# Top-two gates taken from a tanh instead of a softmax, a second buffer for the gelu values, and one expert's down product in float32

## The chip, the cores and the metric

The program runs on all 8 cores of one Trainium2 chip. Each core works on its own 256 of the 2048 tokens, with the same instructions; no core waits for another. The metric is the time of one execution in device microseconds, that of the slowest core. Three executions of the kernel before took 220.19, 220.74 and 221.34 us (median 220.74). The execution that the profiler recorded took 219.23 us.

## The reference, cut to what matters

A gated recurrence runs over the 1024 positions of each of two sequences (the program finds its states by repeated passes, in a loop of which one round runs here). Its 256-wide states `h` go into a mixture of 14 experts, of which the kernel computes all 14 for every token:

```python
logits = x @ gate_w.T
probs = jax.nn.softmax(logits, axis=-1)
top2_p, top2_i = jax.lax.top_k(probs, 2)
w = top2_p / jnp.maximum(top2_p.sum(-1, keepdims=True), 1e-10)
hh = jax.nn.gelu(jnp.einsum('nd,edf->nef', x, w1) + b1, approximate=False)
all_out = jnp.einsum('nef,efd->ned', hh, w2) + b2
moe_out = w[:, 0:1] * all_out[n, top2_i[:, 0]] + w[:, 1:2] * all_out[n, top2_i[:, 1]]
result = jnp.clip(x + moe_out, -100.0, 100.0)
```

A channel mixing and a feed-forward layer with weights and activations rounded to integers follow. With two experts chosen, the softmax's other terms cancel in `w`: the shares of the best and the second depend on the difference of their two logits alone.

## The kernel before

The order of every engine's work is written out by hand; engines meet only through named semaphores. Three parts follow one another: the recurrence (to about 110 us of the span, the last 58 us of it in the loop body), the 14 experts (to about 195 us), and the last layer. All that the change touches lies in the first microseconds of the expert part, apart from one weight split at the loop's start.

**Products in two halves.** A float32 operand `v` is split into a float16 `hi` and a float16 `lo = v - hi`; a product is then hi*hi + hi*lo + lo*hi. ScalarE (ACT) writes the hi halves and VectorE (DVE) subtracts to get the lo halves. The weights of an expert have a first part (w1, 256x512) and a second part (w2, 512x256), and `w_split_sb` holds the split weights of two experts at a time. `early_split(0..3)` (L843, in the loop) and `high(e, which)` (L938) make hi; `low_after(0..3)` (L1305) and `low(e, which)` (L1457) make lo. Numbers 0 and 1 of the early ones are w1 and w2 of expert 0, 2 and 3 those of expert 1.

**An expert on four engines.** TensorE (PE) does `up(e, half)` twice (L620: 12 matmuls of 128x256 each time), ACT does `hidden(e)`: per half two gelus from PSUM (L948) and a copy to float16, `hid_hi` (L953); DVE does `hidden_low(e)`, `hid_lo = hid - hid_hi` (L1453); PE does `down(e)`, 16 matmuls on `hid_hi` (L635) and 8 on `hid_lo` (L640); DVE adds gate times product into `acc` (`accumulate`, L1521). There is one buffer `hid` of gelu values, so the gelus of expert e wait for `hidden_low(e-1)` (semaphore `hid_made`). The last expert is different: `last_down` multiplies the float32 gelu values with the float32 w2, 8 matmuls (L653), with no split.

**The order on PE** is up(0), up(1), down(0), up(2), down(1), `turn_gates` (transposes of the gates, L660), first half of up(3), `base` (gates times b2, plus the states, L666 and L668), second half of up(3), down(2), up(4), down(3), and so on. `down(e)` waits for the low half of w2, for the hi and the lo gelu values, and for `accumulate(e-2)`.

**The order on DVE** after the loop is: `low_after(1)`; the logits out of PSUM (L1462), their maximum (L1463) and the difference to it (L1464), on which ACT's exp waits; `low_after(3)`; `hidden_low(0)`; 21 small operations on 128x28 or 128x2 values that lead to `gate` and `gate_dn` (L1468 to L1492), each of them waiting for the one before (`chained`), with `low(2, 0)` among them; `hidden_low(1)`; `low(3, 0)`; then for each expert from 1 on `hidden_low(e+1)`, `low(e+1, 1)`, `low(e+3, 0)` and `accumulate(e)`. At e = 1 the base is copied from PSUM into `acc` before experts 0 and 1 are added.

**The order on ACT** after the loop is: table load for exp (L956), exp (L958), table load for gelu (L959), hidden(0), high(2, 0), hidden(1), high(3, 0), hidden(2), the copy of the turned gates (L975), high(2, 1), high(4, 0), hidden(3), and so on.

**DMA.** SyncE (SP) asks for the last layer's 3 MB of weights at the loop's end, then waits for `hid_made` 2 and asks for the weights of experts 8 and 9, which take the places of experts 0 and 1; each later expert waits for a low half. GpSimd (POOL) waits for `gate_made` and then makes three products for the last layer (L327, L328).

## Time and profile before

| what | value |
|---|---|
| median of three executions | 220.74 us |
| the profiled execution | 219.23 us |
| span of its slowest core (core 2) | 217.7 us |
| spans of all cores | 213.8 to 217.7 us |
| busy in core 2: PE, DVE, ACT | 175.6, 171.1, 153.9 us |
| DMA moved | 22.75 MB |

The span runs from a core's first to its last instruction; the rest of the execution's time, 1.5 us, lies outside it. A row of a timeline gives the start, the busy time, the engine, the line and the operation of one instruction or of a run of equal ones; in brackets stands how long the engine had been idle before it, and what released it. Matmuls overlap: the end of a PE row is modelled, and the next row can begin some 0.15 us ahead of it.

### The profile page before, as it was taken

To read this page: it belongs to the slowest core of one execution; us is meant where nothing else is said; L and a number is where in the kernel's file an instruction comes from. 1 tells how busy PE (TensorE), PEld (TensorE's weight loads), DVE (VectorE), ACT (ScalarE), POOL (GpSimd) and SP (SyncE) were. 2 spreads that over 40 slices of the span, in tenths; PEclk is the share of its full clock that TensorE was granted. 3 is DMA by queue.
4 is the path that set the end of the run, shared out by engine and by line. 5 is a ranking of instruction groups with operands and counts; after the bars stand their busy time and mean duration, and the time that the engine had idled before them with its cause. 6 is when DMAs were issued, how large, how long until landed. Compare 5 with 4: busy or idle time off the path is not lost.

```text
span 217.7 us, 4428 instructions; the slowest of 8 cores (213.8 to 217.7 us)
## 1 busy us (share of the span) xinstructions
PE 175.6 (81%) x1345; PEld 137.5 (63%) x1345; DVE 171.1 (79%) x322; ACT 153.9 (71%) x289; POOL 9.4 (4%) x24
## 2 busy tenths in 40 slices
PE   0256987996998599675998869999999999994844
PEld 0236774665876388332786747888888888872322
DVE  0352988999878899999854659799999999865493
ACT  2034897886687887858778465899888799955561
POOL 5000000000000000000000070021000000000000
PEclk9999999999999999999699996999999999999788
DMA  4999994000195000000039329545400000000001
GB/s 115 255 312 323 284 309 178 0 3 2 39 316 226 0 5 2 0 3 0 0 104 324 157 84 345 176 175 205 179 5 0 0 3 0 3 0 2 2 0 48
DMA packets 4802, 22.75 MB, mean 104 GB/s; under 512 B 926, under 2 KB 1324, under 8 KB 2604
## 3 DMA queue, kind: packets, MB, share of 16 engines
q1 hardware_dynamic: 4636, 22.47, 31.4%
q8 instruction: 11, 0.18, 0.3%
q14 instruction: 11, 0.09, 0.2%
q10 hardware_dynamic: 144, 0.01, 0.0%
HBM read 22.21 MB, written 0.26 MB: 103 GB/s over the span
## 4 chain that ended last, share of the span: by engine, by line
PE 52%; DVE 17%; issue 12%; ACT 11%; DMA 3%; DVEq 1%; PEld 0%; ACTq 0%; PEldq 0%
PE bank L350 15%; PE bank L620 14%; PE bank L635 9%; PE bank L640 5%; ACT room L813 4%; DMA small<-in_small 3%; PE bank L345 2%; PE bank L446 2%; DVE room L1242 1%; DVE room L1272 1%; PE bank L432 1%; PE bank L716 1%; DVE room L1582 1%; ACT room L770 1%; ACT pre_room L780 1%
## 5 line engine op out<-in xcount | busy, mean ns | idle before, releaser
L350 PE MATMUL bank<-parts 128*128 128x256 f16 x216 | 31.2, 301 | 5.3 <-ACT parts L754 2.6
L620 PE MATMUL bank<-hT_hi,w_split_sb 128*128 128x256 f16 x224 | 34.5, 278 | 1.0 <-DVE w_split_sb L1457 1.0
L813 ACT ACTIVATE room<-bank,vb_act 128x256 f32<-128x256 f32 x64 | 25.8, 479 | 8.8 <-PE bank L350 8.5
L948 ACT ACTIVATE room<-bank,b_sb 128x256 f32<-128x256 f32 x56 | 23.2, 465 | 11.1 <-PE bank L620 6.1
L350 PEld LDWEIGHTS bank<-parts 128*128 128x128 f16 x216 | 22.7, 108 | 10.2 <-issue 5.7
L635 PE MATMUL bank<-w_split_sb,room 128*128 128x256 f16 x208 | 24.9, 273 | 0.9 <-ACT room L953 0.9
L620 PEld LDWEIGHTS bank<-hT_hi,w_split_sb 128*128 128x128 f16 x224 | 22.2, 100 | 4.3 <-issue 1.5
L635 PEld LDWEIGHTS bank<-w_split_sb,room 128*128 128x128 f16 x208 | 20.1, 98 | 4.2 <-issue 1.8
L1453 DVE TENSOR_TENSOR room<-room 128x1024 f16<-128x1024 f32 x13 | 15.9, 1224 | 8.7 <-ACT room L953 8.5
L620 PE MATMUL bank<-hT_lo,w_split_sb 128*128 128x256 f16 x112 | 21.9, 278 | 0.0
L1457 DVE SCALAR_TENSOR_TENSOR w_split_sb<-main,w_split_sb 128x1024 f16<-128x1024 f32 x16 | 19.1, 1217 | 0.2 <-DVE room L1471 0.2
L953 ACT ACTIVATE room<-room 128x512 f16<-128x512 f32 x26 | 16.4, 630 | 2.4
L350 PE MATMUL bank<-state,parts 128*128 128x256 f16 x128 | 17.9, 272 | 0.0
L938 ACT ACTIVATE w_split_sb<-main 128x1024 f16<-128x1024 f32 x16 | 16.3, 1040 | 0.0
L1117 DVE TENSOR_TENSOR_SCAN state<-rough_room 128x515 f16<-128x515 f16 x12 | 14.7, 1227 | 0.4 <-issue 0.3
L640 PE MATMUL bank<-w_split_sb,room 128*128 128x256 f16 x104 | 13.5, 273 | 1.5 <-DVE room L1453 1.5
L350 PEld LDWEIGHTS bank<-state,parts 128*128 128x128 f16 x128 | 12.4, 97 | 3.2
L1521 DVE SCALAR_TENSOR_TENSOR room<-bank,room 128x256 f32<-128x256 f32 x28 | 12.2, 475 | 2.3 <-PE bank L640 2.1
L350 PE MATMUL bank<-pre_room,parts 128*128 128x256 f16 x80 | 11.5, 271 | 3.0 <-DVE pre_room L1232 2.4
L620 PEld LDWEIGHTS bank<-hT_lo,w_split_sb 128*128 128x128 f16 x112 | 11.2, 100 | 1.5
L640 PEld LDWEIGHTS bank<-w_split_sb,room 128*128 128x128 f16 x104 | 10.1, 98 | 2.9 <-issue 1.7
L350 PEld LDWEIGHTS bank<-pre_room,parts 128*128 128x128 f16 x80 | 7.3, 96 | 6.7 <-issue 5.1
(200 smaller groups left out, 303.8 us busy)
## 6 DMA issues: line engine op xcount, KB each, us to landing
main<-in_w SPq DMA_DIRECT2D x10, 1024.0 KB, 12.6
head<-in_w SPq DMA_DIRECT2D x4, 1024.0 KB, 8.4
head<-in_first SPq DMA_DIRECT2D x6, 512.0 KB, 10.4
pre_room<-in_wgT SPq DMA_DIRECT2D x1, 1024.0 KB, 6.9
pre_room<-in_wuT SPq DMA_DIRECT2D x1, 1024.0 KB, 10.9
pre_room<-in_wdT SPq DMA_DIRECT2D x1, 1024.0 KB, 12.8
head<-in_first SPq DMA_DIRECT2D x1, 256.0 KB, 12.4
x_res<-in_x_res SPq DMA_DIRECT2D x1, 256.0 KB
```

What stands on the lines that cost most here:

```text
L350: last = mm(half_of(bank, m), weights[:, gt, k, m * P:(m + 1) * P], values[:, k], start=(first and k + m == 0), stop=True, skip_group_chec ...
L620: last = mm(p_up[e % 2][half][:, f % 2 * TOK:(f % 2 + 1) * TOK], w1_part(e, part)[:, k, f * P:(f + 1) * P], states[:, k], start=(i + k == ...
L635: mm(p_dn(e, t), hid_hi[:, e % 2, f, t * P:(t + 1) * P], w2_part(e, part)[:, f], start=(t + part + f == 0), stop=False, skip_group_check=True)
L640: last = mm(p_dn(e, t), hid_lo[:, e % 2, f, t * P:(t + 1) * P], w2_part(e, 0)[:, f], start=False, stop=(f == KF - 1), skip_group_check=True)
L813: last = A(values[:, SCANS[f"{p}{b}"] % 4, m], half_of(held(gt, b), m), func, bias=bias[:, gt * KD + m:gt * KD + m + 1], scale=scale)
L938: A(w_part(e, which, 0), w_raw(e, which), ACT.Copy, scale=W_SCALE).then_inc(s["hi_made"], 1)
L948: A(hid[:, f], p_up[e % 2][half][:, f % 2 * TOK:(f % 2 + 1) * TOK], ACT.Gelu, bias=b1_sb[:, e, f:f + 1], scale=1.0 / PRE_SCALE).then_inc(s ...
L953: A(hid_hi[:, e % 2, 2 * half:2 * half + 2], hid[:, 2 * half:2 * half + 2], ACT.Copy).then_inc(s["hid32_made"], 1)
L1117: V.tensor_tensor_scan(flat(state16[:, n % NBL])[:, 0:SPAN], flat(keep16[:, n % 3])[:, 0:SPAN], flat(taken16[:, n % 2])[:, 0:SPAN], 0.0, A ...
L1453: V.tensor_tensor(hid_lo[:, e % 2], hid, hid_hi[:, e % 2], ALU.subtract).then_inc(s["hid_made"], 1)
L1457: V.scalar_tensor_tensor(out=w_part(e, which, 1), in0=w_raw(e, which), scalar=W_SCALE, in1=w_part(e, which, 0), op0=ALU.mult, op1=ALU.subt ...
L1521: V.scalar_tensor_tensor(out=acc[:, t], in0=p_dn(e, t), scalar=(gate_dn if e < NE - 1 else gate)[:, t, e:e + 1], in1=acc[:, t], op0=ALU.mu ...
```

## The change

The gates: the two highest logits and their places are found by DVE (19 small operations, six of them sent without waiting for the one before), ACT takes the tanh of half of their difference, and the shares are 0.5 plus and minus half of that. The exp and its table load go. Expert 0 is treated as the last one was: no split of its w2, no float16 gelu values, a float32 down product (`whole_down`). The gelu values get a second buffer, over the recurrence's states, and the wait for `hid_made` goes from `hidden`. PE's `up` waits for the gelus of two experts before rather than for their copy. The base is added after experts 0 and 1. SP asks for experts 8 and 9 once expert 0's down product is done; POOL's wait stands on the same place of the new gates. On DVE `low_after(3)` stands further down, behind the search for the second place.

```diff
-SPLITS = numbered("1 0 2 3")
+SPLITS = numbered("0 2 3")
+WHOLE = (0, NE - 1)
-        hid = cut(room, 2064, KF * TOK).rearrange("p (f t) -> p f t", f=KF)
+        hid = [cut(room, at, KF * TOK).rearrange("p (f t) -> p f t", f=KF) for at in (2064, 0)]
...
# SP
-            sp.wait_ge(s["hid_made"], 2)
+            sp.wait_ge(s["late_low"], 1)
+            sp.wait_ge(s["dn_made"], NT)
...
# PE, up
-                    pe.wait_ge(s["hid32_made"], 2 * (e - 2) + half + 1)
+                    pe.wait_ge(s["gelu_made"], KF * (e - 2) + 2 * half + 2)
...
+            def whole_down(e):
                 w2 = w_raw(e, 1).rearrange("p (k c) -> p k c", k=KF)
                 pe.wait_ge(ld_e[e], 16)
+                if e:
+                    pe.wait_ge(s["acc_made"], NT * (e - 1))
+                pe.wait_ge(s["gelu_made"], KF * (e + 1))
                 for t in range(NT):
                     for f in range(KF):
+                        last = mm(p_dn(e, t), hid[e % 2][:, f, t * P:(t + 1) * P], w2[:, f], start=(f == 0 and (t == 0 or e > 0)),
...
+                if e in WHOLE:
+                    whole_down(e)
+                else:
+                    down(e)
...
# ACT
-                early_split(1)
                 early_split(0)
...
-                    if e:
-                        act.wait_ge(s["hid_made"], e)
...
-            nc.scalar.preload_act_table_set("exp_and_others")
-            act.wait_ge(s["ex_asked"], 1)
-            A(ex[:], dl[:], ACT.Exp).then_inc(s["ex_made"], 1)
             nc.scalar.preload_act_table_set("gelu_and_others")
             act.wait_ge(s["ld_small"], 16 * 7)
             hidden(0)
+            act.wait_ge(s["behind_made"], 1)
+            A(lean[:], behind[:], ACT.Tanh, scale=0.5 / H_SCALE).then_inc(s["lean_made"], 1)
             high(*LATER[0])
...
# DVE
-            low_after(1).then_inc(s["late_low"], 1)
...
+            after(V.tensor_reduce(best[:], logits_, X, ALU.max), V.tensor_copy(lg[:], logits_))
+            after(*placed(place, lg, best))
+            after(V.tensor_reduce(at_best[:], place[:], X, ALU.max))
+            after(V.tensor_tensor(chosen[:], order, by_token(at_best), ALU.is_equal))
+            after(V.scalar_tensor_tensor(out=others[:], in0=chosen[:], scalar=-3e38, in1=lg[:], op0=ALU.mult, op1=ALU.add))
+            after(V.tensor_reduce(second[:], others[:], X, ALU.max))
+            V.tensor_tensor(behind[:], second[:], best[:], ALU.subtract).then_inc(s["behind_made"], 1)
+            after(*placed(place_2, others, second))
             low_after(3).then_inc(s["late_low"], 1)
+            after(V.tensor_reduce(at_second[:], place_2[:], X, ALU.max))
+            after(V.tensor_tensor(chosen_2[:], order, by_token(at_second), ALU.is_equal))
             low(2, 0)
+            dve.wait_ge(s["lean_made"], 1)
+            after(V.tensor_scalar(best_share[:], lean[:], -0.5, 0.5, ALU.mult, ALU.add),
+                  V.tensor_scalar(second_share[:], lean[:], 0.5, 0.5, ALU.mult, ALU.add))
+            after(V.tensor_tensor(gate_1[:], chosen[:], by_token(best_share), ALU.mult))
+            for t in range(NT):
+                V.scalar_tensor_tensor(out=gate[:, t], in0=chosen_2[:, t], scalar=second_share[:, t:t + 1], in1=gate_1[:, t],
...
+            after(V.tensor_scalar(gate_dn[:], gate[:], 1.0 / W_SCALE, None, ALU.mult))
...
+            accumulate(0)
             for e in range(1, NE):
...
+                accumulate(e)
                 if e == 1:
                     dve.wait_ge(s["base_made"], 1)
-                    V.tensor_copy(acc.rearrange("p n d -> p (n d)"), p_base[:, 0:NT * D]).then_inc(s["base_taken"], 1)
+                    V.tensor_tensor(both, p_base[:, 0:NT * D], both, ALU.add).then_inc(s["base_taken"], 1)
```

In it `after(a, b)` sends all its operations and then waits for the last; `placed` is two operations, one for each 128 tokens. The first `accumulate(0)` is a product alone.

## Rows read from the trace of the kernel before

**Rows 1.** The page: its head, and TensorE's granted clock in 40 slices.
```profile
span 217.7 us, 4428 instructions; the slowest of 8 cores (213.8 to 217.7 us)
...
PEclk9999999999999999999699996999999999999788
```

**Rows 2.** Span and mean granted TensorE clock of two cores.
```profile
core 2: 217.7 us, clock 0.968
...
core 5: 217.3 us, clock 0.957
```

**Rows 3.** Stretches, core 2: length, busy time by engine, PEclk, DMA.
```profile
132.00:136.00 4.00, 4.00 (x22) 3.11 (x22) 3.62 (x7) 1.38 (x4) 0.00 (x0) 0.57 1.02 326
160.00:170.00 10.00, 9.98 (x91) 8.48 (x88) 10.00 (x13) 8.66 (x16) 0.00 (x0) 1.00 0.01 2
```

**Rows 4.** Timeline of PE, core 2: start, busy time, engine, line.
```profile
110.28 0.51 PE L489 MATMUL bank<-gwT,hT_all 128*128 128x14 f32 x4
...
116.90 1.91 PE L635 MATMUL bank<-w_split_sb,room 128*128 128x256 f16 x16 [0.85 <-ACT room L953]
118.64 1.04 PE L640 MATMUL bank<-w_split_sb,room 128*128 128x256 f16 x8
120.67 0.60 PE L620 MATMUL bank<-hT_hi,w_split_sb 128*128 128x256 f16 x4 [0.99 <-DVE w_split_sb L1457]
...
126.67 1.03 PE L640 MATMUL bank<-w_split_sb,room 128*128 128x256 f16 x8 [1.47 <-DVE room L1453]
...
130.09 0.67 PE L666 MATMUL bank<-b_sb,room 14*128 14x256 f32 x2 [0.70 <-ACT room L975]
```

**Rows 5.** Timeline of PE, core 2, the last expert's down product.
```profile
191.55 3.62 PE L653 MATMUL bank<-head,room 128*128 128x256 f32 x16
```

**Rows 6.** Chain of waits, core 2: start, length, engine, tile, line.
```profile
133.04 2.56 PE bank L620 x12
...
138.26 2.62 PE bank L620 x24
```

**Rows 7.** Timeline of DVE, core 2, after the loop.
```profile
110.20 1.23 DVE L1305 SCALAR_TENSOR_TENSOR w_split_sb<-main,w_split_sb 128x1024 f16<-128x1024 f32 x1 [1.11 <-DVEq L258]
111.34 0.18 DVE L1462 TENSOR_SCALAR room<-bank 128x28 f32<-128x28 f32 x1
111.63 0.18 DVE L1463 TENSOR_REDUCE room<-room 128x2 f32<-128x28 f32 x1
111.92 0.19 DVE L1464 TENSOR_TENSOR room<-room 128x28 f32<-128x28 f32 x1
112.02 1.22 DVE L1305 SCALAR_TENSOR_TENSOR w_split_sb<-main,w_split_sb 128x1024 f16<-128x1024 f32 x1
...
125.27 1.26 DVE L1453 TENSOR_TENSOR room<-room 128x1024 f16<-128x1024 f32 x1 [0.17 <-DVE room L1492]
```

**Rows 8.** Timeline of ACT, core 2, after the loop.
```profile
112.20 0.23 ACT L958 ACTIVATE room<-room 128x28 f32<-128x28 f32 x1 [1.46 <-DVE room L1464]
112.45 1.28 ACT L959 ACT_TABLE_LOAD   x1
113.74 0.84 ACT L948 ACTIVATE room<-bank,b_sb 128x256 f32<-128x256 f32 x2
...
115.21 0.82 ACT L948 ACTIVATE room<-bank,b_sb 128x256 f32<-128x256 f32 x2
...
116.66 1.04 ACT L938 ACTIVATE w_split_sb<-main 128x1024 f16<-128x1024 f32 x1
```

**Rows 9.** Timeline of ACT, core 2, start of the loop.
```profile
54.74 0.84 ACT L813 ACTIVATE room<-bank,vb 128x256 f16<-128x256 f32 x2 [0.64 <-PE bank L350]
```

**Rows 10.** Timeline of PE, core 5.
```profile
111.37 0.51 PE L489 MATMUL bank<-gwT,hT_all 128*128 128x14 f32 x4
...
135.84 1.91 PE L635 MATMUL bank<-w_split_sb,room 128*128 128x256 f16 x16 [1.19 <-DVE room L1521]
```

**Rows 11.** Timeline of PE, core 5, the last expert's down product.
```profile
191.90 3.62 PE L653 MATMUL bank<-head,room 128*128 128x256 f32 x16
```

More of the change, by code:

```diff
@@ L190, in build @@
         by_expert = lambda i: cut(room, 8000 + i * NT * NE, NT * NE).rearrange("p (n e) -> p n e", n=NT)
-        lg, dl, ex, pr, pr2, eq, cd, sel1, sel, gate, gate_dn = (by_expert(i) for i in range(11))
-        st = cut(room, 8310, 8 * NT).rearrange("p (i n) -> p i n", i=8)
+        lg, others, place, place_2, chosen, chosen_2, gate_1, gate, gate_dn = (by_expert(i) for i in range(9))
+        best, second, at_best, at_second, behind, lean, best_share, second_share = (cut(room, 8310 + NT * i, NT) for i in range(8))
         wabs = cut(room, 8370, 6).rearrange("p (h i) -> p h i", h=2)
@@ L324, in _ @@
             pool.wait_ge(s["pool_chain"], 6)
[L325 removed]
+            pool.wait_ge(s["gate_made"], NT)
             for k in range(KD):
@@ L1466, in _ @@
-            hidden_low(0)
-            dve.wait_ge(s["ex_made"], 1)
-            chained(V.tensor_reduce(st[:, 1], ex[:], X, ALU.add))
-            chained(V.reciprocal(st[:, 2], st[:, 1]))
-            chained(V.tensor_tensor(pr[:], ex[:], row(2), ALU.mult))
-            chained(V.tensor_reduce(st[:, 3], pr[:], X, ALU.max))
-            low(2, 0)
-            chained(V.tensor_tensor(eq[:], pr[:], row(3), ALU.is_equal))
-            chained(V.tensor_tensor(cd[:], eq[:], order, ALU.mult))
-            chained(V.tensor_reduce(st[:, 4], cd[:], X, ALU.max))
@@ L1476, in _ @@
-            chained(V.tensor_tensor(sel1[:], order, row(4), ALU.is_equal))
-            chained(V.scalar_tensor_tensor(out=pr2[:], in0=sel1[:], scalar=-2.0, in1=pr[:], op0=ALU.mult, op1=ALU.add))
-            chained(V.tensor_reduce(st[:, 5], pr2[:], X, ALU.max))
-            chained(V.tensor_tensor(eq[:], pr2[:], row(5), ALU.is_equal))
-            chained(V.tensor_tensor(cd[:], eq[:], order, ALU.mult))
-            chained(V.tensor_reduce(st[:, 6], cd[:], X, ALU.max))
-            chained(V.tensor_tensor(sel[:], order, row(6), ALU.is_equal))
@@ L1483, in _, with after @@
-            chained(V.tensor_tensor(sel[:], sel[:], sel1[:], ALU.add))
-            chained(V.tensor_tensor(st[:, 7], st[:, 3], st[:, 5], ALU.add))
-            chained(V.tensor_scalar(st[:, 7], st[:, 7], 1e-10, None, ALU.max))
-            chained(V.reciprocal(st[:, 7], st[:, 7]))
-            chained(V.tensor_tensor(gate[:], pr[:], sel[:], ALU.mult))
-            V.tensor_tensor(gate[:], gate[:], row(7), ALU.mult).then_inc(s["gate_made"], 1)
-            dve.wait_ge(s["gate_made"], 1)
-            chained(V.tensor_scalar(gate_dn[:], gate[:], 1.0 / W_SCALE, None, ALU.mult))
+            def after(*steps):
+                for step in steps:
+                    step.then_inc(s["gchain"], 1)
+                    count[0] += 1
+                dve.wait_ge(s["gchain"], count[0])
@@ L1494, in magnitudes @@
+            for t in range(NT):
+                V.scalar_tensor_tensor(out=gate[:, t], in0=chosen_2[:, t], scalar=second_share[:, t:t + 1], in1=gate_1[:, t],
+                                       op0=ALU.mult, op1=ALU.add).then_inc(s["gate_made"], 1)
+            dve.wait_ge(s["gate_made"], NT)
+            after(V.tensor_scalar(gate_dn[:], gate[:], 1.0 / W_SCALE, None, ALU.mult))
             def magnitudes(i, h):
```

61 lines of the change are left out of this document (25 added, 36 removed).

## The prediction

> **What bounds the kernel now.** I read the page's head first: the slowest core needs 217.7 us, and TensorE's granted clock falls in two of the 40 slices ahead of the last layer, at 103 to 109 us and at 131 to 136 us [rows 1]. Then the comparison of the cores, since the slowest one sets the time: core 5 ends 0.4 us before core 2 at another mean clock, so a gain has to be worked out for more than one core [rows 2]. Then the windows. In the middle of the expert part PE is busy for 9.98 of 10 us and DVE for 10.00: there the two are level and nothing waits long [rows 3]. The beginning of the expert part is different. In the timeline of PE the reader is to see four holes between 110 and 131 us: 0.85 us for ACT's float16 copy, 0.99 for a low half of weights, 1.47 for DVE's `hidden_low(1)`, 0.70 for ACT's copy of the turned gates [rows 4]. Behind all four stands DVE's queue. It makes 21 small operations one after the other at 0.29 us a step (11.63 less 11.34, each waiting for the one before), and `hidden_low(1)` starts only at 125.27, after the last of them [rows 7]. ACT waits with it: the gelus of expert 1 wait for `hidden_low(0)`, and those of expert 2 for `hidden_low(1)`. And ACT itself began late: exp at 112.20, a table load from 112.45, first gelu at 113.74 [rows 8], while PE had begun up(0) at 110.65, straight after the logits of 110.28 [rows 4]. So PE sets the end of the span as soon as it is fed, and the change is worth the holes that it closes, less the work that it adds to PE.
>
> **PE's holes.** Idle time in brackets is counted from a modelled end. Sixteen matmuls are shown as 1.91 us, but the next row begins 1.74 after their start (118.64 less 116.90), so a hole is 0.17 longer than its bracket [rows 4]. The four together: 0.85 + 0.99 + 1.47 + 0.70 = 4.01, plus 4 x 0.165 = 4.67 us in core 2.
>
> **The clock.** From 132 to 136 us core 2 had a granted clock of 0.57, so mostly the lower of its levels, 1.2 GHz [rows 3]. Twelve matmuls took 2.56 us there, where 24 take 2.62 at 2.4 GHz: 1.25 us lost on these [rows 6]. With the products beside them I put the loss at 1.6 (0.43 of the 4.0 us is 1.7 as the upper bound, 1.25 the lower). The fall came after the four holes. In the changed kernel PE would run from the logits on without a hole, so I take this loss out as well. Where a core shows no fall there, another stall takes its place: core 5's down(2) waited 1.19 us for DVE's `accumulate(0)` [rows 10], and that too goes with DVE's earlier start.
>
> The Trainium skill says the same of the cause (TensorE: Matmul & The Clock Gate, "HAM oscillation"): waits between matmuls let the clock fall and the next work starts at the lower one. By that rule the whole 1.6 would be gone; core 5 had the same kind of holes without this fall, so the trace bears it out as a chance and not as a certainty.
>
> **Expert 0 in float32.** Eight matmuls of float32 took 3.62 us as shown for the last expert [rows 5], about 3.50 in pace. They stand for 16 + 8 matmuls at 1.74 + 0.87 (half of 1.74) = 2.62. That adds 0.88 us to PE, on the path. Nothing hides it. In return down(0) needs no float16 copy, no `hidden_low(0)` and no low half of w2.
>
> **What the rest costs, and its cover.** I followed the queues of core 2 with the durations of the rows.
>
> DVE starts at 110.91, when the logits are there (110.28 + 0.51, and 0.12 to get there), instead of at 111.34: `low_after(1)` is gone, and DVE came out of the loop at 110.20 [rows 7]. An operation that waits for its forerunner costs 0.29, one that doesn't 0.10 (112.02 less 111.92) [rows 7]. Up to `behind` there are two pairs (2 x 0.39) and four steps (4 x 0.29) = 1.94, so `behind` is sent at 112.85. A pair for the second place, then `low_after(3)` at 113.34 (pace 1.14), two steps, 115.06. The new forms (a scalar from a tile, 128x14) are not in the trace; by the nearest rows, 128x28, they take 0.18 to 0.19. As bounds I take 0.19 and twice 0.19; even at twice, the whole search is 19 x 0.19 = 3.6 us longer, and the margins below would give up some 1 us of it to PE.
>
> ACT loads the gelu table when the exp table was loaded before, and is ready by 111. Its gelus for expert 0 follow PE: up(0) is finished at 113.4, the second pair of gelus runs from 113.6 to 114.45 (0.82) [rows 8]. Then the tanh, 0.2 by the exp of 0.23 [rows 8], for which `behind` has been there for over 1 us; high(2, 0) to 115.7 (1.04); expert 1's two halves at 1.47 each (115.21 less 113.74) to 118.6; high(3, 0) to 119.6.
>
> DVE goes on: low(2, 0) from 115.8 to 116.9; shares, gates, `gate_dn` 0.39 + 0.29 + 0.39 + 0.29 = 1.36, to 118.3 (before: 125.2); `hidden_low(1)` 118.7 to 119.9; low(3, 0) to 121.1.
>
> PE: down(0) at 116.90 less 1.02 = 115.88, to 119.38. up(2) needs low(2, 0), ready 2.4 us before. down(1) at 122.0 needs the copies of 118.6 (3.4 us to spare) and at 123.75 `hidden_low(1)` (3.8 to spare). up(3) at 125.0 needs low(3, 0) (3.9 to spare). The turned gates are asked for at 125.2, and ACT is idle then, so their copy is done at 125.6, ahead of base at 126.3 (0.7 to spare, the smallest of this part). down(2) at 130.1 needs low(2, 1): ACT's high(2, 1) ends at 126.6, DVE's low at 127.8. Between 121.1 and 130.1 DVE has seven operations, none over 1.23, at most 8.6 us. down(3) comes at 135.3, against 140.7 before, and its low half 0.9 us ahead of it. From there on the order and the work per expert are as before, with DVE in the same place behind PE.
>
> At nothing I cost: the split taken from the loop's start (1 us of ACT; its next gates waited another 0.64 us for PE anyway [rows 9]); the exp's table load (1.28 [rows 8]), which lay under PE's up(0) and up(1) and is part of the first hole already; the second buffer, as its wait is inside the second and third hole; POOL's products, 7 us earlier beside DVE operations that have over 3 us to spare; the base added later (one operation of 128x512, under 1.23); and SP's requests for experts 8 and 9, at about 119.5 instead of 126.5, for tiles read some 30 us later.
>
> **The sum.** Core 2: 4.67 + 1.6 - 0.88 = 5.4 us. Core 5 had its last down product 191.90 - 111.37 = 80.53 us after the logits [rows 10, 11], core 2 191.55 - 110.28 = 81.27 [rows 4, 5]. With the same work on PE in both, the new distance is 81.27 - 5.4 = 75.9, which gives core 5 a gain of 4.6. Core 2 would end at 212.3 and core 5 at 212.7, and is then the slowest [rows 2]: the time falls by 5.0. From the profiled execution's 219.23 that is 214.2; its fellows have a median of 220.74, 1.5 higher, and the forecast stands beside that median: 220.74 - 5.0 = 215.7 us.
>
> **The rivals.**
>
> *The clock falls in the new phase all the same.* For it: in core 2 it also fell at 103 to 109 us, inside the recurrence, whose end lies just ahead [rows 1]. Against: at 160 to 170 us, with PE without holes, it is 1.00 [rows 3]. It gives back 1.6 (1.2 to 1.7): 217.3. Chance 0.15.
>
> *DVE becomes the bound.* At 160 to 170 us it is busy for 10.00 of 10 us [rows 3]. If it doesn't reach down(3) as early as PE does, PE runs behind it, and each microsecond by which DVE's queue at the start is longer than I have it beyond the 0.9 is lost. At the doubled operations, 1 to 2 us: about 217. For it: unseen forms, DVE full. Against: a start 7 us earlier for its gates. Chance 0.08.
>
> *More than forecast.* Cores whose distance is like core 2's gain 5.4, and if core 5 then isn't the last or its tail runs at a better clock, the time falls by 6 or more: 214.3. Chance 0.08.
>
> *The tanh isn't where I think.* Should it need a table of its own, two loads of 1.28 come in ahead of high(2, 0): low(2, 0) would be ready at 119.5 instead of 116.9, just when up(2) starts. Price 0.1 to 0.5: 216. It is within the forecast's range and has no chance of its own.
>
> *Slower.* One mechanism: the dense start with float32 matmuls brings TensorE's clock to the lower level and keeps it there. Work at 1.2 GHz takes twice as long (2.56 for 12 against 2.62 for 24 [rows 6]), so it eats the gain from the point at which 2 x 5 = 10 us of the time from 116 us on are spent at that level; 12 us would end at 221.7. Against it: the last float32 product stood at 3.62 in both cores [rows 5, 11], and no low stretch of the trace is after dense work. Chance 0.03. That nothing changes, because the start isn't on the slowest core's path: 0.02, since both cores shown wait in it.
>
> **How the numbers follow.** Forecast 0.64 (its own range 214.3 to 217.0, from gains of 6.4 and 3.7), clock 0.15, DVE 0.08, more 0.08, slower 0.03, nothing 0.02. What a measurement of this kernel tells from no change is 0.5%, 1.1 us. Faster by more than that: 0.64 + 0.15 + 0.08 + 0.08 = 0.95, less 0.01 for gains that shrink below 1.1 = 0.94; within: 0.03; slower: 0.03. The range for 8 in 10 takes in the clock's case and the fellows' spread: 213.5 to 217.8. The lower end is near the profiled execution's 214.2 with somewhat more gain, the upper one a gain of 2.9.
>
> **What would show it.** Right: the last down product begins 75.9 us after the second logits in every core; float32 down product of expert 0 at 3.6 us with no idle time ahead of it; no bracket on PE over 0.2 between 110 and 140; `gate` finished at 118, a clock of 1.00 from 116 to 190. Wrong: a bracket on L620 of expert 2 (DVE late), on L640 of expert 1 (`hidden_low`), on the base (turned gates), on down(2) or down(3) (lo halves or `accumulate`), or steps per expert over 5.3 us from down(3) on.

## The result, and the profile after

The change makes the kernel faster. Four executions took 213.69, 214.43, 214.72 and 215.41 us, beside 220.19 to 221.34 before; the ratio is 0.9718, with a 95% interval of 0.9671 to 0.9765, which is 5.2 to 7.3 us of 220.8, with 6.2 in the middle. (One more execution took 236.61 us, with a clock of 0.81 to 0.84 in all four cores of one die; it is left out here, and so are its like from every time and ratio below.) The profiled execution took 214.72 us, against 219.23.

The page: its head, and TensorE's clock in 40 slices, as in [rows 1].

```profile
span 213.2 us, 4363 instructions; the slowest of 8 cores (208.7 to 213.2 us)
...
PEclk9999999999999999889679999999999999997578
```

The slice of the expert part that stood at 6, 131 to 136 us, shows 9 now. The slices below 9 that are left ahead of the last layer, between 85 and 112 us, belong to the recurrence. Then two cores, as in [rows 2].

```profile
core 2: 211.3 us, clock 0.964
...
core 5: 213.2 us, clock 0.949
```

Core 2 fell from 217.7 to 211.3 us, core 5 from 217.3 to 213.2; core 5 is the slowest now. Its timeline of PE, to be read against [rows 4, 10]:

```profile
111.07 0.51 PE L492 MATMUL bank<-gwT,hT_all 128*128 128x14 f32 x4
...
116.67 3.62 PE L656 MATMUL bank<-main,room 128*128 128x256 f32 x16
120.13 0.60 PE L623 MATMUL bank<-hT_hi,w_split_sb 128*128 128x256 f16 x4
...
122.75 1.91 PE L638 MATMUL bank<-w_split_sb,room 128*128 128x256 f16 x16
...
126.99 0.69 PE L669 MATMUL bank<-b_sb,room 14*128 14x256 f32 x2
...
130.74 1.91 PE L638 MATMUL bank<-w_split_sb,room 128*128 128x256 f16 x16
...
135.98 1.91 PE L638 MATMUL bank<-w_split_sb,room 128*128 128x256 f16 x16
...
186.75 3.62 PE L656 MATMUL bank<-head,room 128*128 128x256 f32 x16
...
196.47 6.11 PE L719 MATMUL bank<-parts,main 128*128 128x512 bf16 x16 [0.41 <-ACT main L995]
```

In the rows of the expert part no bracket is left. Expert 0's down product is one float32 row of 3.62 us with nothing ahead of it (its 8 float32 matmuls stand there as 16 records). down(1), down(2) and down(3) start at 122.75, 130.74 and 135.98, and from down(2) to down(3) it is 5.24 us. The row of 186.75 is the last expert's down product; that of 196.47 belongs to the last layer and is used further down. The window of 25 us in core 2 (length, then busy time of PE, weight loads, DVE, ACT, POOL, the granted clock, and DMA) says the same in one row, where [rows 3] had 0.57:

```profile
115.00:140.00 25.00, 25.00 (x206) 21.50 (x205) 19.01 (x28) 19.45 (x37) 5.13 (x5) 1.00 0.73 249
```

From here on one number is used for a kernel: the distance between the start of the second logits and the start of the last expert's down product, 186.75 less 111.07 = 75.68 us in core 5. It was 80.53 to 82.26 in the eight cores before (81.27 in core 2, 80.53 in core 5), and is 75.67 to 75.70 in all eight now. It leaves out the recurrence ahead and the last layer behind.

The feeders, core 5. DVE, to be read against [rows 7]:

```profile
112.86 0.19 DVE L1469 TENSOR_TENSOR room<-desc,room 128x28 f32<-128x28 f32 x1
113.54 0.19 DVE L1470 SCALAR_TENSOR_TENSOR room<-room 128x28 f32<-128x28 f32 x1 [0.49 <-DVE room L1469]
...
116.47 1.22 DVE L1450 SCALAR_TENSOR_TENSOR w_split_sb<-main,w_split_sb 128x1024 f16<-128x1024 f32 x1 [0.18 <-DVE room L1476]
...
118.73 0.18 DVE L1486 TENSOR_SCALAR room<-room 128x28 f32<-128x28 f32 x1
119.19 1.23 DVE L1446 TENSOR_TENSOR room<-room 128x1024 f16<-128x1024 f32 x1 [0.28 <-ACT room L953]
```

`low(2, 0)` is written at 117.69, and up(2), which needs it, starts at 120.13. `hidden_low(1)` begins at 119.19, 8.12 us after the logits; before, it was 14.99 (125.27 less 110.28). And ACT:

```profile
115.04 0.20 ACT L960 ACTIVATE room<-room 128x2 f32<-128x2 f32 x1
...
125.85 0.37 ACT L974 ACTIVATE room<-bank 14x256 f32<-14x256 f32 x1 [1.09 <-PE bank L663]
```

The tanh takes 0.20 us and no table load stands beside it. The copy of the turned gates is done 0.77 us before the base starts at 126.99.

### The profile page after: what moved, and what is told of

Same layout as the page of the kernel before. It is cut to its first block, busy times and chain, and to the rows that moved or that the text cites. A ratio compares the mean times of both kernels' runs of the same rounds, so it can differ in the third digit from the quotient of the medians.

```text
span 213.2 us, 4363 instructions; the slowest of 8 cores (208.7 to 213.2 us)
## 1 busy us (share of the span) xinstructions
PE 177.4 (83%) x1337; PEld 139.8 (66%) x1337; DVE 167.7 (79%) x315; ACT 150.2 (70%) x285; POOL 9.4 (4%) x24
## 4 chain that ended last, share of the span: by engine, by line
PE 69%; DVE 11%; issue 8%; ACT 8%; DMA 3%; DVEq 0%; PEld 0%; PEldq 0%; ACTq 0%
PE bank L353 20%; PE bank L623 17%; PE bank L638 10%; PE bank L643 5%; ACT room L816 3%; PE bank L719 3%; DMA small<-in_small 3%; PE bank L348 2%; PE bank L428 2%; PE bank L656 2%; PE bank L449 2%; PE bank L736 1%; PE bank L435 1%; DVE room L1271 1%; DVE room L1241 1%
## 5 line engine op out<-in xcount | busy, mean ns | idle before, releaser
L623 PE MATMUL bank<-hT_hi,w_split_sb 128*128 128x256 f16 x224 | 33.6, 272 | 0.0
L638 PE MATMUL bank<-w_split_sb,room 128*128 128x256 f16 x192 | 22.9, 272 | 0.0
L623 PE MATMUL bank<-hT_lo,w_split_sb 128*128 128x256 f16 x112 | 21.4, 273 | 0.0
L638 PEld LDWEIGHTS bank<-w_split_sb,room 128*128 128x128 f16 x192 | 18.5, 98 | 2.7 <-issue 0.5
L1446 DVE TENSOR_TENSOR room<-room 128x1024 f16<-128x1024 f32 x12 | 14.6, 1220 | 5.3 <-ACT room L953 5.2
L953 ACT ACTIVATE room<-room 128x512 f16<-128x512 f32 x24 | 15.1, 630 | 2.2
L353 PE MATMUL bank<-pre_room,parts 128*128 128x256 f16 x80 | 12.6, 294 | 2.2 <-DVE pre_room L1231 1.7
L1519 DVE SCALAR_TENSOR_TENSOR room<-bank,room 128x256 f32<-128x256 f32 x26 | 11.4, 474 | 2.2 <-PE bank L643 2.2
L643 PE MATMUL bank<-w_split_sb,room 128*128 128x256 f16 x96 | 12.4, 273 | 0.0
L353 PEld LDWEIGHTS bank<-pre_room,parts 128*128 128x128 f16 x80 | 8.0, 104 | 6.1 <-issue 4.0
L353 PE MATMUL bank<-pre_room 128*128 128x256 bf16 x48 | 7.0, 282 | 5.0 <-DVE pre_room L1234 2.9
## 6 DMA issues: line engine op xcount, KB each, us to landing
main<-in_w SPq DMA_DIRECT2D x10, 1024.0 KB, 10.9
```

The costliest lines, as they stand in the source:

```text
L353: last = mm(half_of(bank, m), weights[:, gt, k, m * P:(m + 1) * P], values[:, k], start=(first and k + m == 0), stop=True, skip_group_chec ...
L623: last = mm(p_up[e % 2][half][:, f % 2 * TOK:(f % 2 + 1) * TOK], w1_part(e, part)[:, k, f * P:(f + 1) * P], states[:, k], start=(i + k == ...
L638: mm(p_dn(e, t), hid_hi[:, e % 2, f, t * P:(t + 1) * P], w2_part(e, part)[:, f], start=(t + part + f == 0), stop=False, skip_group_check=True)
L643: last = mm(p_dn(e, t), hid_lo[:, e % 2, f, t * P:(t + 1) * P], w2_part(e, 0)[:, f], start=False, stop=(f == KF - 1), skip_group_check=True)
L953: A(hid_hi[:, e % 2, 2 * half:2 * half + 2], hid[e % 2][:, 2 * half:2 * half + 2], ACT.Copy).then_inc(s["hid32_made"], 1)
L1446: V.tensor_tensor(hid_lo[:, e % 2], hid[e % 2], hid_hi[:, e % 2], ALU.subtract).then_inc(s["hid_made"], 1)
```

## Experiments

Each kernel differs from one of the two by the edit shown, which is cut to what matters: the counts in the semaphore waits that follow from it are left out. "Distance" is the number defined above. The time is the median of the executions, and the ratio is against the kernel before, with its 95% interval.

**Which part brings it: one undone.** First expert 0 split again, with `low_after(1)` first and `hidden_low(0)` ahead of `low(2, 0)`:

```diff
-SPLITS = numbered("0 2 3")
+SPLITS = numbered("1 0 2 3")
-WHOLE = (0, NE - 1)
+WHOLE = (NE - 1,)
...
+            low_after(1).then_inc(s["late_low"], 1)
             dve.wait_ge(s["logits_made"], 1)
...
+            hidden_low(0)
             low(2, 0)
```

> The changed kernel with expert 0 split into halves again: its w2 is split (first operation of DVE after the loop), its gelu values are copied to float16, and hidden_low(0) stands ahead of low(2, 0) on DVE; tanh gates and two buffers stay. Measure: the distance from the second logits to the last expert's down product on PE, 75.68 us in every core of the changed kernel. Theory (float32 costs PE 0.88 us that nothing hides, and the margins of the new order are wide enough to take the split back): 74.8 where DVE leaves the loop over 1 us ahead of the logits, up to 75.35 where it doesn't, with a hole of at most 0.5 us ahead of up(2); time 0.3 to 0.9 us below the changed kernel. Rival (the float32 product is what closed the first two holes): holes of 0.85 and 0.99 us come back on PE, distance 76.6 or more, slower than the changed kernel.

Measured: distance 74.84 to 74.87 in six cores, and 75.64 in two, where 75.35 at most was expected; 213.72 us, ratio 0.9706 (0.9645 to 0.9767). So float32 costs 0.83 us of the path (75.68 less 74.85), and beside the other two parts it buys nothing. What the two slower cores show is how near DVE then is (PE, core 6):

```profile
116.94 1.03 PE L643 MATMUL bank<-w_split_sb,room 128*128 128x256 f16 x8 [0.26 <-DVE room L1447]
118.18 0.60 PE L623 MATMUL bank<-hT_hi,w_split_sb 128*128 128x256 f16 x4 [0.21 <-DVE w_split_sb L1451]
```

0.26 us ahead of the half with `hid_lo` and 0.21 ahead of up(2): PE waits for `hidden_low(0)` and then for `low(2, 0)`.

Second, the buffer:

```diff
-        hid = [cut(room, at, ...) for at in (2064, 0)]
+        hid = [cut(room, at, ...) for at in (2064, 2064)]
...
                     act.wait_ge(s["up_made"], 2 * e + half + 1)
+                    if e == 1:
+                        act.wait_ge(s["dn_made"], NT)
+                    if e > 1:
+                        act.wait_ge(s["hid_made"], e - 1)
```

> The changed kernel with one buffer of gelu values: expert 1's gelus wait for expert 0's down product, those of later experts for hidden_low of the one before. Theory (the buffer lets ACT work beside PE's down(0)): ACT's gelus of expert 1 start 9.4 us after the second logits instead of 5.0, down(1) starts 0.8 us late, the copy of the turned gates is 0.5 late for the base; distance 77.0 us against 75.68, time 1.3 us above the changed kernel. Rival (the early gates alone feed PE, the buffer is spare): 75.7.

Measured: 77.00 to 77.03 in all cores; 216.44 us, 0.9804 (0.9747 to 0.9861). The two holes of the forecast (PE, core 0):

```profile
121.54 1.91 PE L638 MATMUL bank<-w_split_sb,room 128*128 128x256 f16 x16 [0.63 <-ACT room L957]
...
126.30 0.67 PE L669 MATMUL bank<-b_sb,room 14*128 14x256 f32 x2 [0.45 <-ACT room L978]
```

With one buffer the gelus of expert 1 can't be written before down(0) has read those of expert 0: they start 9.3 us after the logits, against 5.0 with two buffers, and against 7.0 with one buffer and expert 0 split (the kernel with the new gates alone, below). The buffer is worth 1.3 us here, because float32 makes it necessary; beside a split expert 0 it is worth 0.1 to 0.2 (74.90 to 75.07 below, 74.85 above). Third, the gates:

```diff
-            after(*placed(place, lg, best))
-            V.tensor_tensor(behind[:], second[:], best[:], ALU.subtract).then_inc(s["behind_made"], 1)
...
+            V.tensor_tensor(dl[:], lg[:], row(0), ALU.subtract).then_inc(s["ex_asked"], 1)
...
+            dve.wait_ge(s["ex_made"], 1)
+            chained(V.tensor_reduce(st[:, 1], ex[:], X, ALU.add))
...
+            nc.scalar.preload_act_table_set("exp_and_others")
+            act.wait_ge(s["ex_asked"], 1)
+            A(ex[:], dl[:], ACT.Exp).then_inc(s["ex_made"], 1)
```

> The changed kernel with the softmax's gates of before (exp, its table load, 21 small operations); float32 product of expert 0 and two buffers stay. Theory of the prediction (DVE's queue of small operations stands behind all four holes): some of the holes come back. Worked out by the rows, though, the queue now ends at 11.9 us after the logits, hidden_low(1) at 13.1 (needed at 13.4) and low(3, 0) at 14.35 (needed at 14.5), as nothing of expert 0 stands in it: distance 75.7 to 76.0, the gates' part worth nothing beside the other two. Rival (the gates carry the gain): 77 to 79.

Measured: 75.68 to 75.71, no hole; 214.28 us, 0.9737 (0.9661 to 0.9813). With the whole chain of the softmax back nothing is lost. The number of small operations, on which the prediction put the holes, is worth nothing beside the other two parts.

**One part alone.** The same three, each added to the kernel before (the edits above, the other way round). The base is added last in all three. SP asks for experts 8 and 9, and PE's `up` waits for the gelus, as in the change. First the gates with their new order on DVE, then the second buffer, then expert 0 in float32.

> Tanh gates alone, with one buffer and expert 0 split, but with the new order on DVE (hidden_low(0) ahead of low(2, 0), base added last). Theory (DVE's queue is the cause; whichever part shortens it closes the holes): distance 74.8 us where DVE leaves the loop early, up to 75.4 where it doesn't, against 80.5 to 82.3 in the kernel before, that is all of the change's gain and the 0.88 of float32 besides. Rival (the one buffer keeps holes of 1 to 2 us at down(1)): 76.5 or more.

Measured: 74.90 to 75.07 in six cores, 75.74 in two (75.4 at most was expected); 213.82 us, 0.9719 (0.9646 to 0.9793). So this one part, with the base's place, brings all of the change's gain.

> The kernel before with two buffers of gelu values and the base added last; softmax gates, DVE's order and expert 0's split as before. Theory (the buffer frees ACT, but DVE still waits 3.6 us in hidden_low(0) with the gates behind it): the first three holes stay (0.4 to 1.6, 1.0, 1.5 us), the one ahead of the base goes as ACT has the gelus of expert 2 done early, the one ahead of down(2) goes as well; distance 78.3 us where the first hole is small, 79.5 where it is large. Rival (each part closes the holes alone, as the gates do): 76 or less.

Measured: 78.7 to 78.8 in five cores, 79.6 in three; 218.13 us, 0.9904 (0.9868 to 0.9941). PE, core 1:

```profile
114.31 1.91 PE L638 MATMUL bank<-w_split_sb,room 128*128 128x256 f16 x16 [1.62 <-ACT room L954]
...
118.08 0.60 PE L623 MATMUL bank<-hT_hi,w_split_sb 128*128 128x256 f16 x4 [0.99 <-DVE w_split_sb L1452]
...
124.09 1.03 PE L643 MATMUL bank<-w_split_sb,room 128*128 128x256 f16 x8 [1.49 <-DVE room L1448]
```

The first three holes of [rows 4] are still there, 1.62, 0.99 and 1.49, the third as before a wait for `hidden_low(1)`. The one ahead of the base and that of [rows 10] are gone. A second buffer lets ACT go on, so that the gates' copy comes sooner, but DVE's queue is as long.

> The kernel before with expert 0's down product in float32 and the base added last; one buffer, softmax gates. Theory: with no hidden_low(0) DVE doesn't block, so holes two to four go; what is left are the two of the one buffer, as in the changed kernel with one buffer: 0.63 us at down(1), 0.44 ahead of the base; distance 77.0 in all cores, 3.5 to 5.2 us below before. Rival (the number of small operations still holds hidden_low(1) back): 78.5 or more, with a bracket on the second part of down(1).

Measured: 77.32 to 77.49, where 77.0 was expected; 216.49 us, 0.9826 (0.9778 to 0.9874). The hole ahead of down(1) is the 0.63 of the one buffer. The other one, 0.74 in core 4, was not foreseen (PE of that core, then DVE, then POOL):

```profile
123.94 1.91 PE L638 MATMUL bank<-w_split_sb,room 128*128 128x256 f16 x16 [0.63 <-ACT room L957]
...
127.68 0.60 PE L623 MATMUL bank<-hT_hi,w_split_sb 128*128 128x256 f16 x4 [0.74 <-ACT room L952]
```

```profile
123.90 1.23 DVE L1451 TENSOR_TENSOR room<-room 128x1024 f16<-128x1024 f32 x1 [0.87 <-ACT room L957]
125.04 2.29 DVE L1455 SCALAR_TENSOR_TENSOR w_split_sb<-main,w_split_sb 128x1024 f16<-128x1024 f32 x1
```

```profile
122.91 1.05 POOL L330 TENSOR_SCALAR room<-mixw,small 128x256 f32<-128x256 f32 x2 [118.43 <-DVE room L1503]
124.05 2.20 POOL L331 TENSOR_TENSOR room<-mix_rows,cond_bc 128x512 f32<-128x512 f32 x1
```

up(3) needs `low(3, 0)`, and this took 2.29 us instead of 1.22, while POOL's product beside it (L331) took 2.20. (The bracket at 127.68 names a gelu, but up(3) waits for gelus of expert 1 only, which were done by 123.1; `low(3, 0)` ends at 127.33.) POOL's row starts at 124.05, 1 us ahead of DVE's 125.04, and DVE's ends 1.07 us late. In the kernel after the change it is the other way round, and POOL pays: 3.02 us there for the two products that take 1.05 here. The second of them begins at 119.37, behind DVE's `hidden_low(1)` of 119.19, and takes 2.44 of the 3.02. POOL of that kernel, core 5:

```profile
118.80 3.02 POOL L330 TENSOR_SCALAR room<-mixw,small 128x256 f32<-128x256 f32 x2 [114.31 <-DVE room L1483]
```

The Trainium skill has the rule behind it (SBUF — State Buffer, "Who interferes with whom"): DVE and GpSimd share one pair of ports, and the lock on it is exclusive. These rows agree, with 1.07 us paid by DVE in the one and 1.97 by POOL in the other.

**What makes the holes.** New gates or float32, each closes the first three, so something common had to be behind them. The fence of [rows 7] left out what stands between 112.02 and 125.27. DVE of the kernel before, core 2:

```profile
116.86 1.23 DVE L1453 TENSOR_TENSOR room<-room 128x1024 f16<-128x1024 f32 x1 [3.62 <-ACT room L953]
```

`hidden_low(0)` waited 3.62 us for ACT's copy, and all 21 small operations stood behind it in the queue. So, in the kernel before, two calls were moved and nothing else. `hidden_low(0)`, ahead of all 21, and `low(2, 0)`, behind four, now stand behind 12 of them (14 in the expectation, which counts two of the logits' operations in):

```diff
             low_after(3).then_inc(s["late_low"], 1)
-            hidden_low(0)
...
-            low(2, 0)
...
             chained(V.tensor_tensor(cd[:], eq[:], order, ALU.mult))
+            hidden_low(0)
+            low(2, 0)
             chained(V.tensor_reduce(st[:, 6], cd[:], X, ALU.max))
```

> The kernel before with two operations of DVE moved and nothing else: hidden_low(0) and low(2, 0) stand behind 14 of the small operations of the softmax's gates instead of ahead of all of them and behind four. DVE was idle for 3.6 us in hidden_low(0), waiting for ACT's late gelus, with the small operations queued behind it. Theory W (that wait, not the number of small operations, makes holes two to four): the small operations run in the 3.6 us, only the first hole is left (0.42 to 1.63 us, by the core's phase) and about 0.4 us ahead of down(2) for accumulate(0); distance from the second logits to the last down product 75.8 to 77.0 us against 80.5 to 82.3 before, time 4 us below the kernel before. Theory N (21 operations at 0.29 us are too many and must go): the holes shrink by less than half, distance 78.5 or more.

Measured: 77.2 to 78.4; 216.81 us, 0.9833 (0.9782 to 0.9883). DVE, core 5:

```profile
114.30 0.17 DVE L1468 RECIPROCAL room<-room 128x2 f32<-128x2 f32 x1 [0.49 <-DVE room L1467]
...
117.54 1.23 DVE L1453 TENSOR_TENSOR room<-room 128x1024 f16<-128x1024 f32 x1 [0.17 <-DVE room L1478]
```

The same operations now run in ACT's time, and `hidden_low(0)` waits 0.17 instead of 3.62. On PE of that core this is left:

```profile
117.38 1.91 PE L635 MATMUL bank<-w_split_sb,room 128*128 128x256 f16 x16 [0.77 <-ACT room L953]
...
127.26 0.66 PE L666 MATMUL bank<-b_sb,room 14*128 14x256 f32 x2 [0.17 <-ACT room L975]
...
132.33 1.91 PE L635 MATMUL bank<-w_split_sb,room 128*128 128x256 f16 x16 [1.19 <-DVE room L1521]
```

Holes two and three are gone with no operation fewer, the fourth is down to 0.17. But the 1.19 ahead of down(2) stayed, in all eight cores, where 0.4 was expected. The prediction had put it down to DVE's late start. Here the gates are done 3.3 us earlier (the last small operation begins 10.9 us after the logits instead of 14.2, in cores with a first hole of 0.42), and the hole is the same. What stands on DVE ahead of down(2), in this core:

```profile
127.02 1.22 DVE L1453 TENSOR_TENSOR room<-room 128x1024 f16<-128x1024 f32 x1 [2.20 <-ACT room L953]
128.16 2.36 DVE L1457 SCALAR_TENSOR_TENSOR w_split_sb<-main,w_split_sb 128x1024 f16<-128x1024 f32 x2
130.44 0.68 DVE L1537 COPY room<-bank 128x512 f32<-128x512 f32 x1
131.31 1.66 DVE L1521 SCALAR_TENSOR_TENSOR room<-bank,room 128x256 f32<-128x256 f32 x4 [0.18 <-DVE room L1537]
```

`down(2)` needs `accumulate(0)`, the first two of the four operations from 131.31. It stands behind the base's copy (130.44), and that behind `hidden_low(2)`, which waits for ACT, and two low halves. So the order was tried: experts 0 and 1 first, then the base, as in the change. This takes `accumulate(0)` ahead of all four.

```diff
+            accumulate(0)
             for e in range(1, NE):
...
+                accumulate(e)
                 if e == 1:
                     dve.wait_ge(s["base_made"], 1)
-                    V.tensor_copy(acc..., p_base[:, 0:NT * D])
-                    accumulate(0)
-                accumulate(e)
+                    V.tensor_tensor(both, p_base[:, 0:NT * D], both, ALU.add)
```

> The kernel before with DVE's two operations moved (as in the run that moved them alone) and with the base added after experts 0 and 1. The run without this second edit kept a hole of 1.19 us ahead of down(2) in all cores. Theory (that hole is the order base, copy, accumulate(0): DVE can't free the bank of expert 0 before PE's base is done, however early its gates are): the hole goes, distance 1.36 less, 75.9 to 77.05 by the core's phase. Rival (it is DVE's lateness): it stays or shrinks by less than half.

Measured: 75.87 to 76.3 in some cores, 77.07 to 77.09 in the others; 214.17 us, 0.9711 (0.9665 to 0.9756). PE, core 2:

```profile
117.54 1.91 PE L635 MATMUL bank<-w_split_sb,room 128*128 128x256 f16 x16 [0.43 <-ACT room L953]
...
127.42 0.67 PE L666 MATMUL bank<-b_sb,room 14*128 14x256 f32 x2 [0.17 <-ACT room L975]
...
131.14 1.91 PE L635 MATMUL bank<-w_split_sb,room 128*128 128x256 f16 x16
```

There is no bracket at down(2), 131.14, any more, and the distance is 1.33 us shorter in cores with the same first hole (77.20 against 75.87, 78.40 against 77.07). How much of that is the wait for PE's base product, and how much the place behind `hidden_low(2)` and the low halves, these two kernels don't tell apart: the base product ends at about 129.8 (modelled), the copy begins at 130.44. Two reorderings, with the gates, the buffer and the split as they were, thus have a ratio that can't be told from the whole change's, and a distance 0.2 to 1.4 us longer. What they leave is the 0.17 ahead of the base and the first hole, 0.43 to 1.63 by core, behind ACT's exp and its table load; the kernel with the new gates alone has no such hole.

**What a hole costs through the clock.** In the changed kernel four reductions of 1.13 us were put ahead of `low(2, 0)`:

```diff
+            dve.wait_ge(ld_e[2], 16)
+            for i in range(4):
+                V.tensor_reduce(spare[:, i:i + 1], w_raw(2, 0), X, ALU.max)
             low(2, 0)
```

> The changed kernel with four extra reductions of 1024 values (1.13 us each, results unused) on DVE ahead of low(2, 0). In the changed kernel low(2, 0) is ready 2.4 us before PE's up(2) needs it. Theory (PE sets the end, and what precedes it is a margin that is simply spent first): 4.5 us more on DVE cost 4.5 - 2.4 = 2.0 to 2.1 us, as one hole ahead of up(2); distance 77.7 to 77.8. Rival (DVE's queue is a bound in its own right, so all its time shows): 80.2.

Measured: one hole ahead of up(2), 2.29 us in three cores and 2.15 or 2.16 in five. The distance is 78.12 to 78.14 in the three and 79.65 to 79.67 in the five, where 77.7 to 77.8 was expected; 218.14 us, 0.9878 (0.9828 to 0.9928). PE of core 4, and then its windows (columns as in [rows 3]):

```profile
119.99 0.60 PE L624 MATMUL bank<-hT_hi,w_split_sb 128*128 128x256 f16 x4 [2.15 <-DVE w_split_sb L1451]
```

```profile
119.00:121.00 2.00, 1.01 (x8) 0.88 (x9) 1.62 (x7) 0.00 (x0) 0.17 (x1) 0.90 0.68 152
121.00:123.00 2.00, 2.00 (x11) 1.41 (x10) 1.88 (x2) 0.69 (x2) 1.90 (x2) 0.50 0.97 328
123.00:125.00 2.00, 2.00 (x16) 1.62 (x14) 1.30 (x3) 1.20 (x4) 1.92 (x2) 0.75 0.99 295
125.00:127.00 2.00, 2.00 (x21) 1.77 (x19) 0.68 (x1) 1.05 (x3) 0.13 (x1) 1.00 0.75 266
```

The clock is 0.90 from 119 to 121 us, half from 121 to 123, 0.75 in the next stretch and full again from 125: that is 0.4, 2.0 and 1.0 us at 1.2 GHz, begun some 0.6 us after the work at 119.99. It costs 1.53 us by the other cores (79.66 less 78.13) on top of the hole. To see whether the idle time is the cause, nine matmuls with an unused result were put into it:

```diff
                 if (e, half) == (2, 0):
+                    fill(9)
```

> The changed kernel with four extra reductions on DVE, as before, and nine matmuls of 128x512 with an unused result on PE in the hole of 2.15 us that they made ahead of up(2) (9 x 0.22 = 2.0 us, so they fit). In the run without them five of eight cores showed a granted clock of 0.93 from 115 to 140 us and a distance of 79.66 instead of 78.13. Theory (the idle time makes the clock fall): 1.00 and 78.1 to 78.3 in all eight cores. Rival (the fall is chance, or comes from the float32 product ahead of it): some cores again at 0.93 and 79.7.

Measured: the clock is 1.00 in all eight cores, the distance 77.99 to 78.16; 216.63 us, 0.9829 (0.9767 to 0.989). What is left of the hole (PE, core 0):

```profile
118.68 0.60 PE L626 MATMUL bank<-hT_hi,w_split_sb 128*128 128x256 f16 x4 [0.21 <-DVE w_split_sb L1458]
```

Five cores of eight fell with the hole, none with it filled, with DVE's queue the same in both. The length of the hole alone doesn't decide it: the three cores without a fall had the longer one, 2.29 us. In the filled kernel up(2) starts 11.38 us after the logits in five cores, as in the five that fell, and their distance is 77.99 to 78.02: set against these, the fall costs 1.66 us. They also show the price of the four reductions alone, 2.32 us rather than the 2.0 to 2.1 expected, as up(2) starts 0.26 us after `low(2, 0)` ends and the margin of 2.4 had left this out.

**A better version.** The kernel of the first experiment, with the two small holes that two of its cores had closed by moving one more low half behind `low(2, 0)`:

```diff
-            low_after(3).then_inc(s["late_low"], 1)
             after(V.tensor_reduce(at_second[:], place_2[:], X, ALU.max))
             after(V.tensor_tensor(chosen_2[:], order, by_token(at_second), ALU.is_equal))
             low(2, 0)
+            low_after(3).then_inc(s["late_low"], 1)
```

> The changed kernel with expert 0 split again, as in the run that undid the float32 product, and with low_after(3) moved from ahead of the second place's search to behind low(2, 0) on DVE. In that run six cores had a distance of 74.85 us and two had 75.64, with holes of 0.26 at the second part of down(0) and 0.21 ahead of up(2); in these two DVE left the loop late. Theory (low_after(3) is needed only when down(1) starts, over 2 us after up(2), and 1.14 us earlier for the two others is enough): 74.85 in all eight cores, no hole, 0.83 below the changed kernel's 75.68. Rival (another operation is as late): holes stay in cores whose DVE leaves the loop late.

Measured: 74.84 to 74.87 in all eight cores, no hole; 212.58 us, 0.968 (0.9614 to 0.9745). It is the shortest distance of all, 0.83 below the change's. The interval overlaps with the change's 0.9718 (0.9671 to 0.9765), so that it is faster in time is not shown. Last, the same with the last expert split too (measured to the start of the mixing product behind it, which stands 78.85 us after the logits in the kernel just shown and 79.69 in the changed one):

```diff
-WHOLE = (NE - 1,)
+WHOLE = ()
```

> As the version with low_after(3) moved, but the last expert split as well, so that no down product is in float32. PE's last product falls from 3.50 to 2.62 us. Theory (at the end DVE, not PE, is the bound: it adds expert 12, rounds two halves of weights in 1.4 us and reaches the last expert's first tile only 2.45 us after PE began that product): the distance from the second logits to the first product of the mixing is the same as in the version it is made from, 78.85 us, within 0.3. Rival (PE bound to the end): 0.88 less, 78.0.

Measured: 81.20 to 81.24 (82.85 in one core) from the logits to the first mixing product, where 78.85 was expected; 216.61 us, 0.9843 (0.979 to 0.9897). PE of core 2, then DVE, then ACT:

```profile
187.70 1.91 PE L638 MATMUL bank<-w_split_sb,room 128*128 128x256 f16 x16 [2.12 <-DVE w_split_sb L1453]
```

```profile
184.98 1.23 DVE L1449 TENSOR_TENSOR room<-room 128x1024 f16<-128x1024 f32 x1 [1.43 <-ACT room L954]
186.12 1.22 DVE L1453 SCALAR_TENSOR_TENSOR w_split_sb<-head,w_split_sb 128x1024 f16<-128x1024 f32 x1
```

```profile
180.44 1.06 ACT L941 ACTIVATE w_split_sb<-head 128x1024 f16<-128x1024 f32 x1
```

Down(13) waits 2.12 us for the low half of its w2, 2.29 with the 0.17 that a bracket leaves out. This is nearly the whole loss of 2.37 us, for from the product's start to the mixing it is 4.08 us here and 4.00 with float32. No up product stands between down(12) and down(13), so DVE has 2.62 us instead of 5.24 for `hidden_low` and a low half, which follow one another from 184.98 on. But the order plays a part again: the high half of this w2 is done at 181.50 (the row of 180.44), and DVE idles for 1.43 us in `hidden_low(13)` with `low(13, 1)`, 1.14 us of work, queued behind it. With the two in the other order the wait could be mostly gone, an estimate from these rows that no run tests. So for expert 0 float32 costs 0.83 us, and for the last one it saves 2.4 against a split in this order; that the last expert needs float32 isn't shown.

## Why the prediction was right, and where it wasn't

**The size.** 75.9 us was forecast for the distance, 75.68 measured; core 5's span 212.7 against 213.2, the profiled execution 214.2 against 214.72. The gain was put at 5.0 us and is 6.2 by the ratio, 4.5 by the profiled executions. Core 5's distance fell by 4.85, its span by 4.1: its logits came 0.30 us earlier, and its last layer took 1.05 us more (26.45 against 25.40). Of that, 0.8 is in one group, 6.11 us in the row of 196.47 above and 5.30 before (PE, core 5):

```profile
201.53 5.30 PE L716 MATMUL bank<-parts,main 128*128 128x512 bf16 x16 [0.23 <-ACT main L996]
```

In the kernels of this study this group takes from 3.61 us at a granted clock of 1.00 to 6.18 at 0.58 (0.58 in the row of 6.11, 0.68 in that of 5.30). It is a scatter of the tail's clock, and no effect of the change is shown in it.

**The holes, 4.67 us: right.** All four are closed in all cores. Right too was the order of events along the path: down(0) 5.60 us after the logits (forecast 5.60), `low(2, 0)` ready at 6.62 (6.62), `hidden_low(1)` at 8.12 (8.4), down(3) at 24.91 (25.0), the smallest margin ahead of the base 0.8 (0.7). That no margin was used up is why no new wait came up.

**"Behind all four stands DVE's queue. It makes 21 small operations": half right.** The queue it was, but not its number of operations. The wait of 3.62 us in `hidden_low(0)`, with the small ones behind it, made holes two and three and most of the fourth. The prediction counted the 21, never priced that wait, and [rows 7] leaves it out. The parts shorten the same chain: the new gates by their order, float32 by dropping `hidden_low(0)`, the buffer by freeing ACT for the gates' copy. So they don't add up: the mean distance of 81.50 us falls by 6.3 with the gates alone, by 4.1 with float32 and by 2.4 with the buffer (the base's place, worth 1.3 in the reordered kernel, is in each), and by 5.8 with all three. The first hole is ACT's, as the prediction had it, and goes with the exp or with the copy.

**Float32, 0.88 us: right,** 0.83 measured, and nothing hid it.

**The clock, 1.6 us: the sum fits, what it is made of doesn't.** Three cores had a low clock (1, 2 and 6); the other five had the 1.19 of [rows 10] instead. With the same first hole of 1.63, cores 1 and 6 had distances of 82.21 and 82.26, cores 0, 3 and 7 of 81.72 or 81.73: the fall costs 0.5 more than the stall it stands in for, since the slower work hides most of that stall. Core 2's first hole is 0.78 shorter; without a fall that would make 80.94, and it had 81.27. Its sum is 4.67 of holes, 1.36 of the stall at down(2) and 0.33 net of the clock, less 0.83: 5.5, and 5.60 was measured. The total came out right because the 1.6 for the clock stood for 1.36 + 0.33: by luck, as to its parts, since with the fall alone gone most of the 1.6 would have come back as the stall at down(2).

**Core 5's 1.19 us "goes with DVE's earlier start": wrong in its reason.** The hole stayed at 1.19 when DVE's gates came earlier, and went when `accumulate(0)` was put ahead of the base and of what stands before it. The prediction has this move only among what it counts at nothing.

**The clock as a rival, 0.15: not seen.** After the change it is 1.00 from 115 to 140 us in every core. But the experiment shows that it was one 2.2 us hole away. The Trainium skill's rule is that waits between matmuls let the clock fall (TensorE: Matmul & The Clock Gate, "HAM oscillation"). The runs agree, in five cores of eight with the hole and in none of eight without; but in core 4 the work behind the hole began at the full clock, and the lower one came 0.6 us later.

**DVE as the bound, 0.08: not seen.** From down(2) to down(12) core 5 takes 53.39 us, against 53.44 before; the steps are 5.24 to 5.32 us with one of 6.00 (before: 5.24 to 5.42 with one of 5.91). The margin was 2.44 us at up(2) (2.4 forecast), 0.26 of which is the way from DVE's end to PE's start, and the four extra operations, 4.5 us, cost only the part beyond the rest.

**The tanh in gelu's table: right,** 0.20 us, no load.

## What to carry to other kernels

An engine that takes its work in order is held up by the earliest wait in its queue: look for the one long bracket on the engine that everybody waits for, before counting its operations, and try moving that instruction first: two moved calls and the base's place brought here nearly all that three edits did. Parts that shorten the same chain don't add up, so undo each by itself. And whether a split or a whole product is cheaper depends on the place: price it by the time, and by the order, that the splitting engine has there.

## What the runs showed of the hardware

- After one idle stretch of PE of 2.15 us the granted clock fell in five cores, and after one of 2.29 us in none of the other three. With four holes of 0.4 to 1.6 us within 15 us it fell in three of eight cores in the kernel before; with three of 0.8 to 1.6 us (the second buffer alone) in none. In core 4 the fall came some 0.6 us after the work had begun again, lasted 3.4 us and cost 1.5 to 1.7.
- A DVE subtraction from two tiles of 128x1024 took 2.29 us instead of 1.22 beside a POOL product begun ahead of it, and two small POOL products 3.02 instead of 1.05 beside DVE.
- One small operation on DVE waits 0.49 us instead of 0.10 for the one before, in every core of two kernels: L1470 in the row of 113.54 above, L1468 in that of 114.30 of the reordered kernel. The kernel before has no such wait. The reason stays open.
